# Side banks of the last batch counted by its own order, and its token statistics one phase earlier

### What does this kernel compute?

```python
qn = layernorm(x, ln_q_g, ln_q_b)                  # (4, 256, 256)
q = qn @ Wq * scale
k, v = jnp.split(media @ Wkv, 2, axis=-1)          # media (4, 1601, 128), 16 heads of 64
sim = jnp.einsum('bhid,bhjd->bhij', q, k)
sim = jnp.where(media_mask[:, None, None, :], sim, neg_inf)
attn = jax.nn.softmax(sim, axis=-1)
out = jnp.einsum('bhij,bhjd->bhid', attn, v)       # then reshaped to (4, 256, 1024)
x = x + jnp.tanh(attn_gate) * (out @ Wo)
h = layernorm(x, ln_ff_g, ln_ff_b)                 # statistics s, normalised tokens n
h = jax.nn.gelu(h @ W1, approximate=False) @ W2
x = x + jnp.tanh(ff_gate) * h
...                                                # then the second layer
```

### Which lines change?

The side banks of the last batch are counted along its own list up to R.7; R.7 and all behind it keep the banks that they had. All readers of a bank ask for it with the order that they walk. The statistics s.1 and s.2 and the normalised tokens n.0 and n.1 stand one phase earlier, n.2 stays behind A.5, and GpSimd takes the root of the three variances behind the sums of pair 3 and no longer of pair 4.

```diff
-LAST_EXTRAS = {("A", 2): "s.0", ("A", 3): "s.1", ("A", 4): "s.2", ("A", 5): "n.0 n.1 n.2", ("F", 5): "z.0 z.1",
+LAST_EXTRAS = {("A", 2): "s.0 s.1", ("A", 3): "s.2", ("A", 4): "n.0 n.1", ("A", 5): "n.2", ("F", 5): "z.0 z.1",
                ("R", 7): "w.0 h.0.0", ("S", 7, 6): "h.0.1 g.0.0 g.0.1", ("A", 7): "h.1.0",
                ("D", 7): "z.2 g.1.0 h.1.1 g.1.1"}
...
-    def side_banks():
+    def side_banks(order):
         table, n = {}, 0
-        for item in BODY:
+        for item in order:
             if item[0] == "M":
                 n += n % 2
             if item == ("G", PAIRS - 2):
...
-    BANK = side_banks()
+    BANK = side_banks(BODY)
+
+
+    LAST_BANKS = side_banks(LAST[:LAST.index(("R", PAIRS - 1))])
...
     def bank_of(order, item):
-        return FIRST_BANKS.get(item, BANK[item]) if order is FIRST else BANK[item]
+        own = FIRST_BANKS if order is FIRST else LAST_BANKS if order is LAST else BANK
+        return own.get(item, BANK[item])
...
-                    if not next_batch and j == 4:
+                    if not next_batch and j == 3:
                         pool.wait_ge(S["ff_var"], BATCH - 1)
                         nc.gpsimd.tensor_tensor(rstd[:, 0:BATCH - 1, :], var[:, 0:BATCH - 1, :], mhalf[:, 0:BATCH - 1, :],
                                                 ALU.pow).then_inc(S["ff_rstd"], 1)
...
-                        nc.scalar.copy(od[:, :], aux[BANK[("A", n)]]).then_inc(S["od_in"], 1)
+                        nc.scalar.copy(od[:, :], aux[bank_of(order, ("A", n))]).then_inc(S["od_in"], 1)
...
-                            pair = aux_pair[BANK[item] // 2]
+                            pair = aux_pair[bank_of(order, item) // 2]
...
-                                xs[:, b, t, :], aux[BANK[("O", n)]][:, t * DIM:(t + 1) * DIM], gates[:, 0:1],
+                                xs[:, b, t, :], aux[bank_of(order, ("O", n))][:, t * DIM:(t + 1) * DIM], gates[:, 0:1],
...
-                            pair = aux_pair[BANK[item] // 2]
+                            pair = aux_pair[bank_of(order, item) // 2]
...
-                        bank = aux[BANK[("A", n)]]
+                        bank = aux[bank_of(order, ("A", n))]
```

### What does the profiler show before the change?

The page is one execution under the profiler, slowest core; times in us unless marked ns, Lnnn a source line. Parts: engine busy times, 40 slices in busy tenths (PEclk is TensorE's granted clock), DMA queues, the critical chain, the costliest instruction groups (busy, mean ns, idle before and its releaser), DMA issues.

```text
span 867.9 us, 18230 instructions
## 1 busy us (share of the span) xinstructions
PE 831.4 (96%) x7777; PEld 698.4 (80%) x7777; DVE 591.0 (68%) x968; ACT 465.6 (54%) x727; POOL 401.2 (46%) x189
## 2 busy tenths in 40 slices
PE   4999999999999999999999999999999999998986
PEld 3788888888888888888888888888888778887775
DVE  7856788867577888675688886756788622126375
ACT  5755666657356666573566665635555441226352
POOL 2445565655625656556256565553566650000002
PEclk9999999999999999999999999999999999999999
DMA  9100001000000010000000000000000700000201
GB/s 283 26 1 2 2 5 37 1 2 2 2 1 2 10 32 1 2 2 2 2 1 2 2 1 2 2 2 2 1 2 4 214 1 1 1 1 1 77 1 48
DMA packets 20559, 16.80 MB, mean 19 GB/s; under 512 B 1008, under 2 KB 19456, under 8 KB 20480
## 3 DMA queue, kind: packets, MB, share of 16 engines
q1 hardware_dynamic: 20192, 15.38, 6.0%
q10 hardware_dynamic: 288, 0.27, 0.1%
HBM read 14.59 MB, written 1.05 MB: 18 GB/s over the span
## 4 chain that ended last, share of the span: by engine, by line
PE 81%; DVE 11%; ACT 4%; POOL 2%; issue 1%; DMA 1%; ACTq 0%; POOLq 0%; DVEq 0%
PE psum L1284 21%; PE psum L1298 17%; PE psum L345 15%; PE psum L1253 6%; PE psum L1209 4%; PE psum L1313 3%; PE psum L1060 3%; PE psum L1074 3%; PE psum L1148 2%; DVE mx L901 2%; DVE ot L931 1%; DVE k_lo L890 1%; PE psum L1304 1%; ACT v L614 1%; POOL acc L450 1%
## 5 line engine op out<-in xcount | busy, mean ns | idle before, releaser
L450 POOL TENSOR_TENSOR acc<-acc,ring 128x1024 f32<-128x1024 f32 x128 | 306.8, 2397 | 18.7 <-POOL acc L445 0.5
L901 DVE TENSOR_REDUCE mx<-psum 128x2 f32<-128x800 f32 (+2 forms) x256 | 245.2, 989 | 84.5 <-PE psum L1253 72.4
L631 ACT ACTIVATE ring<-psum 128x1024 f32<-128x1024 f32 x192 | 197.0, 1027 | 65.7 <-PE psum L1284 59.2
L445 POOL TENSOR_TENSOR acc<-ring 128x1024 f32<-128x1024 f32 x32 | 77.0, 2405 | 271.6 <-ACT ring L631 271.6
L1298 PE MATMUL psum<-ring,v 128*64 128x256 f32 (+1 forms) x1664 | 186.7, 381 | 1.8
L1298 PEld LDWEIGHTS psum<-ring,v 128*64 128x64 f32 (+1 forms) x1664 | 116.7, 137 | 61.1 <-DVE k_lo L890 3.9
L1284 PE MATMUL psum<-nm,maskrow 64*128 64x256 f32 (+1 forms) x832 | 123.9, 294 | 0.6 <-ACT ring L631 0.6
L1284 PE MATMUL psum<-q_lo,k_hi 64*128 64x256 f32 (+1 forms) x832 | 116.9, 278 | 0.0
L1284 PE MATMUL psum<-q_hi,k_hi 64*128 64x256 f32 (+1 forms) x832 | 116.7, 277 | 0.0
L1284 PE MATMUL psum<-q_hi,k_lo 64*128 64x256 f32 (+1 forms) x832 | 116.5, 277 | 0.0
L623 ACT COPY od<-psum 128x512 f32<-128x512 f32 x32 | 18.8, 588 | 161.0 <-PE psum L1304 161.0
(11 more groups left out here) (150 smaller groups left out, 1352.9 us busy)
## 6 DMA issues: line engine op xcount, KB each, us to landing
nat<-in_ctx_dram SPq DMA_DIRECT2D x7, 768.0 KB
w<-in_L_xattn_W_dram SPq DMA_DIRECT2D x2, 1024.0 KB, 8.7
wo<-in_L_xattn_Wo_dram SPq DMA_DIRECT2D x1, 1024.0 KB, 9.7
out_dram<-t_res SPq DMA_DIRECT2D x8, 128.0 KB, 1.7
mask<-in_mask_BxS_bk_dram SPq DMA_DIRECT2D x4, 200.1 KB, 7.1
nat<-in_ctx_dram SPq DMA_DIRECT2D x2, 384.0 KB, 7.4
ring<-in_L_xattn_Wkv_dram SPq DMA_DIRECT2D x2, 384.0 KB, 6.2
wq<-in_L_xattn_Wq_dram SPq DMA_DIRECT2D x1, 768.0 KB, 6.7
```

The source lines that it names most:

```text
L445: nc.gpsimd.tensor_tensor(acc[:, :, :, :], ring[:, 0, :, :, :], ring[:, 1, :, :, :], ALU.add)\
L450: nc.gpsimd.tensor_tensor(acc[:, :, :, :], acc[:, :, :, :], ring[:, g, :, :, :], ALU.add)\
L631: nc.scalar.activation(ring[:, g, :, :, :], score_set[m % 2].rearrange("p (h i q) -> p h i q", h=2, i=2), ACT.Exp).then_inc(S["p_ready"], 1)
L901: nc.vector.tensor_reduce(mx[:, t, :, c], pair[:, :, 0:min(c1, KEYS) - c0], axis=AX.X, op=ALU.max).then_inc(S["m_max"], 1)
```

### What were the times without the change?

| | |
|---|---|
| time, median of 3 runs | 870.41 us (870.37 to 870.51) |
| profiled execution | 869.72 us, its span 867.9 us |
| TensorE matmul busy | 831.4 us (96%) |
| VectorE busy | 591.0 us (68%) |
| ScalarE busy | 465.6 us (54%) |
| GpSimd busy | 401.2 us (46%) |
| granted TensorE clock | 0.997 of full speed |

### Did it help?

About level: a run takes 0.26% less time than it did.

The kernel takes 867.97 us (11 runs, 866.97 to 868.32) beside 870.16 us for the kernel before in the same comparison (11 runs, 869.42 to 870.51): 2.19 us less, ratio 0.9974 with a 95% interval of 0.9965 to 0.9982. The profiled execution took 868.11 us, its span is 866.3 us and its granted clock 0.998 of full speed.

What follows compares the result with a forecast made beforehand. TensorE, computing for 96% of the span, was taken as the bound, so only its gaps counted: 1.3 us from banks plus 0.63 from moved tokens, 1.9 us off 870.4, forecast 868.5 us, range 867.3 to 869.9.

Steps and rivals of the forecast that it cites:

- the three places: Last batch: TensorE's waits at K.5.0 and K.6.0, 0.65 us each, and behind A.5, 0.63 us, were to go.
- The size of that term: K.5.0 and K.6.0, in the phases of A.3 and A.4: new banks remove two TensorE waits, 2 x 0.65 = 1.3 us.
- the second key product: Last batch: the eighth step's banks come up only with this product, 1.26 us after the first.
- there the end is set by GpSimd's sums and the fold behind them, so I count nothing.: Phase of A.5: a V product waits for a bank too, but removing that wait was counted as nothing.
- The moved tokens: Behind A.5: two normalised tiles left of six, first maximum some 1.3 us earlier, TensorE's 0.63 us wait gone.
- The way to the other side: Phase of A.4: VectorE work ahead of the maxima and late sums delay third scores, about 872.3 us; slower 0.07.

### Why was the prediction right, and the step that missed?

The forecast was 868.5 us, 1.9 us less than before; 867.97 us came, 2.19 us less in the same comparison. The direction and the three places held. One term was struck out that should have counted, one was a little short, and one wait shrank where I had it vanish. Below, a phase is the distance between ScalarE's copies behind two neighbouring denominators D, about 20 us.

**The main cause: the first key product had shared a bank with the last maximum.** With the old banks TensorE, which is busy for 96% of the span, stood 0.65 us at the first key product K.5.0 and again at K.6.0, until VectorE had read the eighth pair of maxima out of the bank. With only the new banks, and the vector work where it was, the kernel took 868.91 us beside 870.35 (ratio 0.9985, interval 0.9976 to 0.9993), and three phases lost 0.72, 0.73 and 0.17 us: 1.62 of the 2.26 us that the whole change takes out between D.2 and D.7. With only those two products put on a bank of the seventh step, 1.1 us went; in each of the two phases a second product then waited on a bank of the eighth. The wait for a bank stays in the program: the Trainium skill, "PSUM — Partial Sum Buffer", section "PSUM bank collisions raise a hardware error", asks that semaphores guard a bank against a second engine, and says that the hardware neither arbitrates nor stalls there. No run here leaves the semaphore out. What the runs show is that the choice of the bank decides what the wait costs.

**The size of that term.** I took the 0.65 us of idle time in TensorE's matmul rows for each of the two places; the phases shrank by 0.73 and 0.72 us. That makes 1.45 where I had 1.3. The weight loads in front of the two products show the whole of it: idle for 0.90 us before, for 0.18 and 0.19 us after. The matmul row shows less because a key product that need not wait starts some 0.07 us before the end recorded for the matmul ahead of it. I also put the second key product, where a bank of the eighth step comes up again, 1.26 us behind the first; the rows have 1.36 (626.57 and 627.93 us), and nothing hung on it.

**The step that failed: "there the end is set by GpSimd's sums and the fold behind them, so I count nothing."** I said this of the V product behind K.7.0, which waited for the eighth maximum too. The phase did become shorter by 0.17 us, with the new banks alone as with the whole change. Here are the weight load and the matmuls of D.5, before and after; the fold ended at 676.39 and 675.40 us:

```profile
676.44 0.26 PEld L1304 LDWEIGHTS psum<-acc,ones 128*64 128x64 f32 x4 [0.17 <-DVE acc L919]
...
676.55 0.60 PE L1304 MATMUL psum<-acc,ones 128*64 128x256 f32 x4
...
675.45 0.26 PEld L1308 LDWEIGHTS psum<-acc,ones 128*64 128x64 f32 x4 [0.17 <-DVE acc L923]
...
675.57 0.60 PE L1308 MATMUL psum<-acc,ones 128*64 128x256 f32 x4
```

The load did wait for the fold, as I had read. But D.5's matmuls followed A.5's without a gap, and the fold came only 0.16 us ahead of them, before and after. Both ways to D.5 were as good as equally long, and both became 0.17 us shorter, so the term that I put at nothing was worth 0.17 us. What I had wrong is that GpSimd's sums keep their length. The sum over pair 5 took 12.82 us before and 12.65 us after, and all of the difference lies in its last add, 2.63 beside 2.45 us. VectorE's multiply `ot` meets that add. It started at 672.23 us before and at 671.25 us after, and in both kernels the add ended 2.64 us later, at 674.87 and 673.88 us. With the new banks alone it was 2.65 us. The multiply stands behind the key products of the phase, so it came forward by the 0.17 us that TensorE no longer waited, and the add's end and the fold came forward with it. With an add of 2.63 us the weight load would have started at about 675.63 us, behind the 675.57 us at which its matmul in fact started (an estimate from these rows), so without the shorter add not all of the 0.17 us would have come through. No run holds the add at its old length; how much would have been lost stays open.

**The moved tokens.** I predicted that with two normalised tiles left behind A.5 the 0.63 us wait of TensorE for the first maximum would go, as that maximum would end 1.3 us earlier. The idle time went from the matmul row, and the phase lost 0.65 us; with the moved work alone on the old banks it lost 0.64 us, and the kernel took 869.73 us, which eleven runs do not quite tell from no change. But the maximum came only 0.65 us earlier in its phase: VectorE was free 1.3 us earlier and then waited 0.57 us for scores. And the weight load still waits 0.26 us for that maximum, of 0.90 before; before the change the phases behind D.2, D.3 and D.4 have the same wait, 0.26 to 0.27 us, where VectorE is idle ahead of the maximum. With statistics and root moved but all six tiles left in place the kernel took 870.45 us beside 870.35, no change, so this part of the edit gains nothing by itself and only makes the other possible.

**The way to the other side did not open.** I named a late first maximum in the phase of A.4, caused by the work put ahead of it. VectorE was still idle 0.73 us before the maxima there. The tight place is one phase earlier. The fold of pair 3 ended at 636.53 us, 0.15 us ahead of D.3's first matmul, where it had been 0.82 us ahead (635.95 and 636.77 us). GpSimd's adds start at the pace of before; a second cut of 0.73 us in that phase would run into them.

**Nothing was given back up to D.7.** The last phase measured, 21.73 us, stayed 21.74, and the terms add up: 0.73 + 0.72 + 0.17 + 0.65 - 0.01 = 2.26 us from D.2 to D.7, beside 2.19 us by the medians.

### What carries over to other kernels?

When a shortened copy of a software pipeline (a last batch, an epilogue) reuses buffer numbers that were dealt out for the full order, look at the seams: the first user behind a burst should get the buffer that was drained longest ago, and the burst's last buffer should go to the third user or a later one. Here the first product on the last maximum's bank cost 0.73 us, the second 0.17 us, and the third, which stands there now, waits for no maximum. Work on a helper engine costs the bottleneck only where it stands between a late release and the next thing that the bottleneck needs; move just enough of it to reach the point where the helper waits again, and take room for it from a phase with idle time before the same instruction. For gains of some tenths of a per cent, compare phase by phase between two fixed instructions: medians of eleven runs did not quite tell a change of 0.6 us from none, and one trace showed it.

### What did the runs show of the hardware?

A VectorE multiply from two SBUF tiles (`ot`, 128x256) takes 0.42 us if it starts before GpSimd's last add of a pair. If it starts behind it, it lasts until that add is over, and some 0.28 us more. Behind A.4 in the kernel after, GpSimd began first, as the timeline of both engines shows:

```profile
651.56 2.37 POOL L454 TENSOR_TENSOR acc<-acc,ring 128x1024 f32<-128x1024 f32 x1
...
651.72 2.48 DVE L935 TENSOR_TENSOR ot<-od,rec 128x256 f32<-128x256 f32 x1
```

Behind A.5 in the kernel before, VectorE began first by 0.01 us, and it was the add that took longer, 2.63 us instead of some 2.4:

```profile
672.23 0.42 DVE L931 TENSOR_TENSOR ot<-od,rec 128x256 f32<-128x256 f32 x1
672.24 2.63 POOL L450 TENSOR_TENSOR acc<-acc,ring 128x1024 f32<-128x1024 f32 x1
```

By the Trainium skill, "SBUF — State Buffer", section "SBUF: two separate sides", an instruction of VectorE with two SBUF inputs and one of GpSimd that reads SBUF exclude each other for their whole length, and whoever starts first holds the ports. The traces agree that whoever starts second is held up, with 2.48 us and 2.63 us. The add's record grew by only some 0.25 us for a multiply of 0.42 us, less than that length. What counts for the fold is when the multiply starts: behind A.5 it began 0.01 us ahead of the add before and 0.18 us ahead of it after, and the add took 2.63 and 2.45 us:

```profile
671.25 0.43 DVE L935 TENSOR_TENSOR ot<-od,rec 128x256 f32<-128x256 f32 x1
...
671.43 2.45 POOL L454 TENSOR_TENSOR acc<-acc,ring 128x1024 f32<-128x1024 f32 x1
```

In the phase of A.4 the stretched multiply cost nothing, since the fold behind it ended almost 1 us ahead of D.4 (655.60 and 656.57 us). No run was made for the meeting of the two alone.

The start of the kernel is less even than its middle: by six profiled executions, one of each kernel, the copy behind D.1 came between 596.04 and 597.49 us, though nothing ahead of it differs, while the phases that no edit touched agree within 0.03 us.
